# Reordering ScalarE's copies and VectorE's pair products around the last local row, with the class row's products in three parts

**Trace summary.** The page is one execution under the profiler, slowest core; times in us unless marked ns, Lnnn a source line. Parts: engine busy times, 40 slices in busy tenths (PEclk is TensorE's granted clock), DMA queues, the critical chain, the costliest instruction groups (busy, mean ns, idle before and its releaser), DMA issues.

```text
span 365.1 us, 6990 instructions
## 1 busy us (share of the span) xinstructions
PE 340.3 (93%) x2298; PEld 303.2 (83%) x2298; DVE 268.3 (73%) x594; ACT 187.6 (51%) x475; POOL 166.3 (46%) x212
## 2 busy tenths in 40 slices
PE   8899999999999999999697888999988999999894
PEld 8798898989888897988464556799988999999794
DVE  0842253787758664785997898858888999998986
ACT  1555565555655565555445223245434677767541
POOL 5443236445545538548510000654651444445854
PEclk9999999999999999999999999999999999999998
DMA  7990031558993000042000006001237365584232
GB/s 279 417 254 6 1 126 74 200 202 219 296 362 117 3 0 3 0 157 75 0 2 1 0 0 203 29 11 37 77 102 262 115 200 201 189 277 145 57 88 72
DMA packets 30574, 44.34 MB, mean 121 GB/s; under 512 B 3944, under 2 KB 25296, under 8 KB 30544
## 3 DMA queue, kind: packets, MB, share of 16 engines
q1 hardware_dynamic: 29584, 41.31, 34.4%
q0 software_dynamic: 960, 2.64, 2.4%
HBM read 33.90 MB, written 10.04 MB: 120 GB/s over the span
## 4 chain that ended last, share of the span: by engine, by line
PE 61%; DVE 23%; issue 5%; ACT 5%; POOL 4%; DVEq 0%; ACTq 0%; POOLq 0%
PE psum L1102 15%; PE psum L1017 15%; PE psum L1280 5%; PE psum L1265 5%; PE psum L1001 4%; PE psum L944 3%; PE psum L1240 3%; PE psum L1054 3%; DVE h_hi L2169 3%; PE psum L1226 2%; DVE h_lo L2171 2%; DVE att_raw L1772 2%; DVE w_lo L2154 1%; DVE att_prod L1778 1%; PE psum L1159 1%
## 5 line engine op out<-in xcount | busy, mean ns | idle before, releaser
L1663 DVE TENSOR_TENSOR patch_lo<-psum,patch_hi 126x384 fp32r<-126x384 f32 x72 | 31.9, 484 | 56.9 <-ACT patch_hi L689 56.9
L1017 PE MATMUL psum<-conv_hi,patch_hi 126*128 126x258 f32 x180 | 54.0, 300 | 0.0
L1565 POOL TENSOR_TENSOR w_lo<-w_raw,w_hi 128x512 fp32r<-128x512 f32 x23 | 32.2, 1403 | 44.3 <-ACT w_hi L846 39.3
L1017 PE MATMUL psum<-conv_hi,patch_lo 126*128 126x258 f32 x180 | 51.1, 284 | 0.0
L1017 PE MATMUL psum<-conv_lo,patch_hi 126*128 126x258 f32 x180 | 50.9, 283 | 0.0
L1463 POOL TENSOR_TENSOR redsum<-redsum,cen 128x258 f32<-128x258 f32 x32 | 23.6, 739 | 58.3 <-ACT cen L699 58.1
L1453 POOL TENSOR_TENSOR rs<-ve,minus_half 128x1 f32<-128x1 f32 x15 | 13.0, 870 | 56.0 <-DVE ve L1679 55.9
L728 ACT ACTIVATE kv<-psum 128x512 f32<-128x512 f32 x36 | 21.6, 600 | 24.9 <-PE psum L1102 24.9
L1017 PEld LDWEIGHTS psum<-conv_lo,patch_hi 126*128 126x128 f32 x180 | 34.2, 190 | 0.0
L699 ACT ACTIVATE cen<-psum 128x258 f32<-128x258 f32 x36 | 14.0, 388 | 39.3 <-PE psum L1017 39.3
L1017 PEld LDWEIGHTS psum<-conv_hi,patch_hi 126*128 126x128 f32 x180 | 34.1, 189 | 0.0
(11 more groups left out here) (345 smaller groups left out, 1021.8 us busy)
## 6 DMA issues: line engine op xcount, KB each, us to landing
w_raw<-in_L_ffn_W_dram SPq DMA_DIRECT2D x14, 1024.0 KB, 5.4
lines<-in_x_dram SPq DMA_DIRECT2D x6, 1764.0 KB, 8.4
x_rows<-zeros SPq DMA_DIRECT2D x1, 3770.0 KB, 20.3
y_rows<-zeros SPq DMA_DIRECT2D x1, 3072.0 KB, 23.8
x_block<-x_rows SPq DMA_DIRECT2D x6, 260.0 KB, 4.9
y_rows<-y_block SPq DMA_DIRECT2D x4, 256.0 KB, 6.1
out_dram<-h SPq DMA_DIRECT2D x5, 128.0 KB, 1.7
conv_raw<-in_L_tok_conv_w_dram SPq DMA_DIRECT2D x1, 588.0 KB, 3.9
```

Source lines behind the costliest of these rows:

```text
L1017: last = nc.tensor.matmul(dst, p, w, start=(m == 0), stop=(m == len(passes) - 1))
L1565: nc.gpsimd.tensor_tensor(lo(u), raw, hi(u).bitcast(F32), ALU.subtract).then_inc(pool_lo_done, 1)
L1663: V.tensor_tensor(patch_lo[0:K, t % 2, a:b, :], psum[0:K, PATCH_BANK[(2 * t + g) % 3], 0:(b - a) * P].rearrange("p (k t) -> p k t", t=P), ...
```

**Old kernel.**

| what | before |
|---|---|
| time, median of 3 runs | 366.42 us (366.37 to 366.84) |
| the profiled execution's own time | 367.0 us |
| its span on the core, mean granted clock | 365.1 us, 0.997 |
| busy over the span | PE 93%, DVE 73%, ACT 51%, POOL 46% |
| chain that ended last, by engine | PE 61%, DVE 23%, issue 5%, ACT 5%, POOL 4% |
| VectorE's waits, 178 to 206 us: for the last local row's product (L1882) | 2.0 us |
| the same, for the class row's keys and values (L1894) | 0.7 us |

**Reference program.**

```python
# tokenizer, for each of 4 positions: local attention over 9 patches, then
local_out = red + agg @ la_proj_w + la_proj_b
patch_out = local_out @ mod_w + mod_b
# class row: needs all 4 local rows
gkv = _ln(local_out) @ ga_wkv
gagg = softmax(gq * scale . gk) . gv
cls_out = cls + gagg @ ga_proj_w + ga_proj_b
h = concat([patch_out, cls_out])                 # 128 x 5 x 256
# attention among the 5 tokens
q, k, v = h @ Wq + bq, h @ Wk + bk, h @ Wv + bv   # 16 heads of 16
scores = q . k / 4 + bias[h, i, j]
h = layernorm(h + softmax(scores) . v)
# 8 experts, the 2 best of each token
h = layernorm(h + ffn(h))
```

**Change tried.** It moves ScalarE's eighth weight split from step 45, and the copy of the second low part from step 46, to step 47, behind the copy of the last turned sum (`proj`, w = 3). It cuts `score_own` into its multiplication and its sum, and puts the multiplication for w = 2 at step 49; `score_others(1)` goes from step 49 to 48. For the class row the product with the query and key weights, 512 wide, becomes two of 256 (keys first, then queries), with the values third, and VectorE takes the class row's keys (`score_others`) ahead of its queries (`multiply_own`, `sum_own`). The filler matmuls ahead of the sums over the tokens go from 10 to 2.

```diff
--- before.py
+++ after.py
@@ -388,10 +388,11 @@
 
         QKV_STEP = (39, 42, 44, 51)
         OWN_STEP = (42, 47, 51, 55)
-        OTHER_STEP = (None, 49, 51, 55)
+        OTHER_STEP = (None, 48, 51, 55)
+        MULTIPLY_STEP = (42, 47, 49, 55)
         WIDEN_STEP = 9
         WARM = {48: 4}
-        WARM_ATTEND = 10
+        WARM_ATTEND = 2
         WARM_GATE = (6, 4, 4)
         GATE_WARM_BANK = 3
         WARM_START = 12
@@ -403,7 +404,14 @@
         CLASSO = GATT + 2
         SPLIT0 = NT + 2
         LOW_STEP = (41, 44)
+        LOW_COPY = (43, 47)
+        LAST_SPLIT = PROJ_STEP[NW - 1]
         STEPS = CLASSO + 6
+
+        def qkv_parts(w):
+
+            q, k, v = ((n * C, n * C + C) for n in range(3))
+            return ((0, 2 * C), v) if w < NW else (k, q, v)
 
         def extras(s):
 
@@ -426,7 +434,7 @@
 
             found = []
             for kind, w in extras(s - 1):
-                found += [(kind, w, part) for part in range(2 if kind == "qkv" else 1)]
+                found += [(kind, w, part) for part in range(len(qkv_parts(w)) if kind == "qkv" else 1)]
             if s == BIAS_STEP:
                 found.append(("kv_bias", 0, 0))
             if s == KEY_STEP:
@@ -739,7 +747,8 @@
                 elif kind == "gkv":
                     nc.scalar.activation(gkv_sb[:, w, :], src[:, 0:H8 + C], ACT.Copy).then_inc(result_copied, 1)
                 elif kind == "qkv":
-                    dst = (aqk, av)[part][:, T - 1 - w, :]
+                    a, b = qkv_parts(w)[part]
+                    dst = av[:, T - 1 - w, :] if a == 2 * C else aqk[:, T - 1 - w, a:b]
                     nc.scalar.activation(dst, src[:, 0:dst.shape[1]], ACT.Copy).then_inc(result_copied, 1)
                 elif biased(kind, w):
                     nc.scalar.activation(hs[:, NW if kind == "gproj" else w, :], src[:, 0:C], ACT.Copy
@@ -774,13 +783,13 @@
                     if s == NP * w + SCORE + 2:
                         act.wait_ge(shifted, w + 1)
                         nc.scalar.activation(score[:, 2], score[:, 1], ACT.Exp).then_inc(exp_done, 1)
-                if SPLIT0 <= s < SPLIT0 + J:
-                    j = s - SPLIT0
+                if SPLIT0 <= s < SPLIT0 + J - 1 or s == LAST_SPLIT:
+                    j = min(s - SPLIT0, J - 1)
                     act.wait_ge(w1_loaded if j < J // 2 else w2_loaded, 16)
                     raw, hi, _ = piece(j)
                     nc.scalar.activation(hi(0), raw, ACT.Copy).then_inc(w_hi_done, 1)
-                if s - 2 in LOW_STEP:
-                    copy_low(LOW_STEP.index(s - 2))
+                if s in LOW_COPY:
+                    copy_low(LOW_COPY.index(s))
                 if s == GATT:
                     act.wait_ge(shifted, NW + 1)
                     nc.scalar.activation(gscore[:, 2], gscore[:, 1], ACT.Exp).then_inc(exp_done, 1)
@@ -986,8 +995,7 @@
 
                 i = result_order.index(("qkv", w, part))
                 wait_bank(pe, i)
-                a, b = (0, 2 * C) if part == 0 else (2 * C, 3 * C)
-                add_bias(i, a, b)
+                add_bias(i, *qkv_parts(w)[part])
 
             def turn_patches(t):
                 pe.wait_ge(patches_gathered, t + 1)
@@ -1069,8 +1077,8 @@
                 elif part == 0 and w < NW - 1:
                     qkv_bias(w, 0)
                     qkv_bias(w, 1)
-                elif part == 1 and w == NW:
-                    qkv_bias(w, 1)
+                elif part == 2:
+                    qkv_bias(w, 2)
                 pe.wait_ge(turn_copied, ti + 1)
                 if kind == "kv":
                     pe.wait_ge(turn_lo_done, w + 1)
@@ -1084,10 +1092,10 @@
                     width = 2 * C
                 else:
                     b = plain_turns[ti] % 3
+                    a, b_end = qkv_parts(w)[part] if kind == "qkv" else (0, 0)
                     wt, width = {"query": (wq_sb[:], C + H8), "proj": (proj_sb[:], C), "mod": (mod_sb[:], C),
                                  "gkv": (gwv_c[:], H8 + C), "gquery": (gwq_sb[:], C), "gproj": (gproj_sb[:], C),
-                                 "qkv": (qkv_w[:, :, 0:2 * C] if part == 0 else qkv_w[:, :, 2 * C:3 * C],
-                                         2 * C if part == 0 else C)}[kind]
+                                 "qkv": (qkv_w[:, :, a:b_end], b_end - a)}[kind]
                     passes = [(turn_f[:, b, k * P:(k + 1) * P], wt[:, k, :]) for k in range(KC)]
                 if kind == "gkv" and w == 0:
                     pe.wait_ge(gwv_centred, 1)
@@ -1137,6 +1145,7 @@
                     qkv_bias(NW - 1, 1)
                 if s == CLASSO + 1:
                     qkv_bias(NW, 0)
+                    qkv_bias(NW, 1)
                 for item in turns(s):
                     turn(item)
                 if s in LOW_STEP:
@@ -1771,16 +1780,21 @@
                 by_head = pair_prod[:, first:first + n].rearrange("p n (h d) -> p n h d", h=H16)
                 V.tensor_reduce(dst, by_head, AX_X, ALU.add).then_inc(pairs_scored, 1)
 
-            def score_own(w):
-
-                dve.wait_ge(result_copied, copied("qkv", w, 0))
+            def multiply_own(w):
+
+                dve.wait_ge(result_copied, copied("qkv", w, 0 if w < NW else 1))
                 n, at = w + 1, w * w
                 link(V.tensor_tensor(pair_prod[:, at:at + n, :], aqk[:, T - n:, C:],
                                      aqk[:, T - n, 0:C].unsqueeze(1).broadcast_to([P, n, C]), ALU.mult))
+
+            def sum_own(w):
+
+                n, at = w + 1, w * w
                 sum_heads(att_raw[:, T - n, :, T - n:].rearrange("p h j -> p j h"), at, n)
 
             def score_others(w):
 
+                dve.wait_ge(result_copied, copied("qkv", w, 0))
                 n, at = w, w * w + w + 1
                 link(V.tensor_tensor(pair_prod[:, at:at + n, :], aqk[:, T - w:, 0:C],
                                      aqk[:, T - 1 - w, C:].unsqueeze(1).broadcast_to([P, n, C]), ALU.mult))
@@ -1921,15 +1935,18 @@
                     V.tensor_tensor(gagg[:], prod[:, 0, :], prod[:, 1, :], ALU.add).then_inc(gagg_done, 1)
                     dve.wait_ge(gagg_done, 1)
                 for w in range(NW):
+                    if s == MULTIPLY_STEP[w]:
+                        multiply_own(w)
                     if s == OWN_STEP[w]:
-                        score_own(w)
+                        sum_own(w)
                     if s == OTHER_STEP[w]:
                         score_others(w)
                 if s == CLASSO + 5:
-                    score_own(NW)
                     score_others(NW)
-
-            dve.wait_ge(result_copied, copied("qkv", NW, 1))
+                    multiply_own(NW)
+                    sum_own(NW)
+
+            dve.wait_ge(result_copied, copied("qkv", NW, 2))
             settle()
             dve.wait_ge(rel_loaded, 16)
             dve.wait_ge(pairs_scored, 2 * T - 1)
```

**Predicted.** The bound was the path through the last local row, with VectorE almost without waits from about 204 us to the token softmax. 0.9 + 0.97, about 1.9 us, plus about 0.2, less a little, gave 364.6 us, between 363.9 and 365.8.

**Effect.** The edit saved 0.67% of the run time.

The time fell from 366.39 us to 364.03 us (medians of six runs each). The ratio is 0.9933, 95% interval 0.992 to 0.9946: faster by 2.0 to 2.9 us.

The account below looks back on a forecast made before the run.

Parts of the forecast that it names:

- ScalarE's order: ScalarE ahead of the last local row: turned sum copied before weight split and low copy; about 0.9 us goes.
- The moved multiplication: VectorE's 0.97 us multiplication, on the path at 206.68, moves behind the local row, ahead of the wait for class keys.
- Two of VectorE's waits: Waits for the local row and class keys: both hold the moved pair products, with some 0.2 us to spare.
- The parted class row gains little itself: At the class row: little gain, since VectorE still has older pairs to do when the keys come.
- The parting makes the values 0.3 us later: Class row's values about 0.3 us longer, eating most of ScalarE's 1.33 us wait ahead of the exponential.
- Fewer fillers: Ahead of the sums: first sum starts when operands are there, not after 2.39 us of filler; about 0.2 us.
- The rival: TensorE idles ahead of the sums, falls to half clock; some 3 us longer, 367.5 us; chance of slower 0.05.
- A little taken off for losses in the experts: Behind the softmax: what follows should simply start earlier, less a little for losses in the experts; no size given.
- the terms named: The gains given sizes: 0.9 us for the copy, 0.97 us for the multiplication, about 0.2 us for fewer fillers.
- the two large terms: On the path through last local row and class row: 0.9 us plus 0.97 us, about 1.9 us.

**Why the prediction was right.**

The main cause of the outcome, 2.36 us faster by the medians: two pieces of work left the one path that leads from the last of the four local rows, through the class row that needs them all, to the softmax over the tokens. ScalarE copies the last turned sum (`agg`, transposed on TensorE) ahead of a weight split and a copy of a weight's low part, instead of behind them. That alone shortened the stretch from the last addition that makes `agg` to the softmax's exponential, 26.39 us before, by 1.03 us. And VectorE multiplies the third row's pairs in a wait further up, instead of on the path. That alone shortened it by 0.88 us. With both, and nothing else of the change, the stretch was 1.87 us shorter and the ratio of times 0.9936 (0.9915 to 0.9957): 364.0 us, where the whole change took 364.03. What the parted class row and the fewer fillers add, some 0.4 us, shows in the traces and not in the times. The whole change took 2.26 us off the stretch up to ScalarE's second normalised row, and the 130 us behind it stayed as they were, within what the traces differ by.

Point by point:

- ScalarE's order, put at 0.9 us: 1.03 us in the run that changed it alone. The copy started right behind ScalarE's copy of the values, and the two moved pieces fitted behind it. The 0.9 us was counted from the end of the value copy, but in that run the turned sum's copy started 0.10 us ahead of that end (195.66 against 195.76 us), and that is most of what was missing. The trace before shows what the copy waited for: the sum was turned at 196.44 us, its copy started at 197.54, and ScalarE was busy in between with the work that stood ahead. The Trainium skill ("TensorE: Matmul & The Clock Gate", section "Architectural detail: the array is 16× 32×32, not 1× 128×128") states that ScalarE's queue is strictly first in, first out; the trace agrees.
- The moved multiplication, put at 0.97 us: 0.88 us alone, since the class row's joint copy of queries and keys then came about 0.1 us too late for VectorE; with the class row parted VectorE did not wait for its copies.
- Two of VectorE's waits hold the moved pieces with some 0.2 us to spare: they hold them. In the trace after, 0.19 us of waiting is left ahead of the local row, as said. Ahead of the class row's keys and values it is 0.65 us, more than said; but GpSimd's reciprocal root, which the same instruction needs, ended only 0.24 us ahead of it there.
- The parted class row gains little itself, since VectorE still has older pairs to do when the keys come: right. It is worth 0.16 us together with taking the keys first, and VectorE's older pairs ended 1.06 us after the keys' copy (211.87 against 210.81 us, whole change with 10 fillers). What the prediction left out is where the 0.16 us comes from: with both orders moved and the class row in one piece, VectorE was ready for it just as the joint copy ended, and the parting takes that small wait away.
- The parting makes the values 0.3 us later, which eats most of the 1.33 us that ScalarE waits ahead of the exponential: this step was wrong, though little hung on it. With the class row in one piece and both orders moved the value copy started 17.23 us after the start of the last `agg` addition, in parts 17.22 us. The wait did shrink, to 0.33 us, but it was 0.46 us with VectorE's order alone already. There VectorE's subtraction ahead of the exponential started 24.91 us after that mark instead of 25.78, while ScalarE's last copy ahead of it stayed at 24.46.
- Fewer fillers, put at 0.2 us: 0.24 us, from the traces with 10 and with 2. The rival, TensorE idling down to half its clock for 3 us more, did not come: the granted clock stayed at 1.00 (2.4 GHz) from 206 to 244 us, across a wait of 1.08 us.
- A little taken off for losses in the experts: the terms named come to 2.07 us and the forecast was 1.8 us (366.4 to 364.6), so some 0.25 us was taken off. No run shows such a loss. The stretch behind the second normalised row took 130.45 us before and 130.63 after, with 130.18 to 130.64 in the other four traces: 0.18 us more lies within what these traces differ by, so a loss of that size is neither shown nor excluded. With the named terms alone the forecast would have been 364.35 us, against 364.03 measured.

So the two large terms, 1.9 us together, were right in mechanism and in sum (1.87 us), with one put 0.13 us too small and the other 0.09 us too large. The forecast was still 0.6 us too slow: the measured time lies only 0.13 us inside the fast end of the stated range, 363.9 us. What stays open: the medians say 2.36 us and the trace 2.26; the interval, 2.0 to 2.9 us, doesn't part them.

**What to carry to other kernels.**

On an engine that works in order, look at what stands between the moment an input of the critical path is ready and the moment its instruction starts; work that only has to be done some time later goes behind it. Work that is ready early but stands on the path belongs in a wait further up, if the wait is longer than the work and stays so once the other gains have shortened it: here 0.19 us was left. When a change is worth 0.6% of the time, measure it between two marks inside the trace: here TensorE's first work on loaded data began anywhere from 5.81 to 6.85 us in the six traces, and the last `agg` addition, behind which the change acts, came anywhere from 194.12 to 195.34 us.

**What the runs showed of the hardware.**

GpSimd's small reciprocal root (`rs`, 128x1) took 0.67 us before, with a multiplication of 0.42 us on VectorE beside it, and 1.20 us after, with the one of 0.95 us that the change put there. In the trace after it took 0.55 us at 231.84, 232.71 and 234.48 us, where VectorE ran nothing with two inputs in SBUF beside it. Spans on GpSimd are rough, but the pattern is plain. The rows of before, then of after (VectorE's of 0.95 us at 198.18 is shown above):

```profile
200.42 0.42 DVE L1785 TENSOR_TENSOR att_prod<-aqk 128x256 f32<-128x256 f32 x1
200.58 0.67 POOL L1453 TENSOR_TENSOR rs<-ve,minus_half 128x1 f32<-128x1 f32 x1 [14.76 <-DVE ve L1679]
```

```profile
198.34 1.20 POOL L1462 TENSOR_TENSOR rs<-ve,minus_half 128x1 f32<-128x1 f32 x1 [13.75 <-DVE ve L1688]
...
225.92 1.48 DVE L525 TENSOR_TENSOR att_prod<-av,att_s 128x1280 f32<-128x1280 f32 x1
226.08 1.73 POOL L1462 TENSOR_TENSOR rs<-ve,minus_half 128x1 f32<-128x1 f32 x1 [26.54 <-DVE ve L1688]
```

It ended 0.41 us after VectorE's multiplication in both (201.25 against 200.84, 199.54 against 199.13), and again beside the weighed tile of 1.48 us (227.81 against 227.40). The Trainium skill says of this ("SBUF — State Buffer", section "SBUF: two separate sides") that VectorE with two inputs in SBUF and a GpSimd operation that reads SBUF contend for a shared pair of ports, an exclusive lock that whichever starts first holds for its whole instruction. The three pairs agree: VectorE started first each time, and the end goes by VectorE's end. The root still ended 0.24 us ahead of the instruction that needs it (L1908 at 199.78 us), so it cost nothing here. By the same 0.41 us, an estimate that no run tried, a multiplication over 0.24 us longer in that wait would have put the root onto the path.

One product of 128x512 in four matmul records took 1.98 us in the trace before, and two of 128x256 in eight records 1.99 us after: parting it cost TensorE next to nothing (0.01 us), and the first half's copy could start 0.85 us sooner (1.22 us of waiting on ScalarE instead of 2.07).
